# A graph network on one core: straight-line programs, a plan for the dense tiles, states kept undivided, one-byte edge keys

## The edit

- The loops of four steps are gone: every engine's program is written out, from one list of pairs (edge step, dense tile).
- The list places the 196 dense tiles anew: nine in the lead-in, one after each of the last nine of the 14 groups of one-hots, two after the count, one with each step of pass one, four after it, 77 spread over the 100 steps of pass two, and four after that.
- The 256 target numbers of a step, loaded for every step into all lanes (128 KB), are replaced by one-byte ranks within the tile, computed by TensorE in the lead-in, and loaded once for all passes.
- Passes one and two store the sums as VectorE writes them, without ScalarE's copy that divided them by the degree; the selection matrix of passes two and three carries 1/degree instead.
- The table is laid out in rows of four counts, so that its scan has other steps; the x gathers of the first four steps are issued ahead of the table. Some small work per step is done once for all steps.

```diff
+LEAD_GROUPS = range(5, 14)
+LEAD = len(LEAD_GROUPS) + 2
+EVERY = STEPS + 1
+GAP = 4
...
-        def walk(eng, step):
-            groups, g = (3 * STEPS + SLOTS) // SLOTS, 0
-            while g < groups:
-                same = [kinds(SLOTS * g + p) for p in range(SLOTS)]
-                e = g + 1
-                while e < groups and [kinds(SLOTS * e + p) for p in range(SLOTS)] == same:
-                    e += 1
-                if e - g == 1:
-                    for p in range(SLOTS):
-                        step(SLOTS * g + p, g, p, same[p])
-                else:
-                    with eng.Fori(g, e) as i:
-                        for p in range(SLOTS):
-                            step(SLOTS * i + p, i, p, same[p])
-                g = e
...
+        def plan():
+            dense, steps = iter(range(LEAD, DENSE + 4)), []
+            def both(e):
+                steps.append((e, next(dense)))
+            def alone(n):
+                for _ in range(n):
+                    steps.append((-1, next(dense)))
+            for e in range(STEPS):
+                both(e)
+                if e % EVERY == EVERY - 1:
+                    alone(1)
+            for _ in range(GAP):
+                both(None)
+            left = DENSE - LEAD - len(steps) - GAP
+            for j in range(STEPS):
+                more = (j + 1) * left // STEPS > j * left // STEPS
+                steps.append((STEPS + j, next(dense) if more else None))
+            for _ in range(GAP):
+                both(None)
+            alone(4)
+            steps.extend((e, None) for e in range(2 * STEPS, EDGES))
+            steps.extend((None, None) for _ in range(GAP))
+            return steps
...
+        def width(es, d):
+            return 12 if edge_pass(es[2]) == 1 else 10 if edge_pass(es[0]) == 1 else 4 if is_dense(d) else 0
+        NO_EDGES = (None,) * 5
+        def run_steps(step):
+            chain, es = LEAD, NO_EDGES
+            for e, d in plan():
+                if e != -1:
+                    es = (e, *es[:4])
+                now = NO_EDGES if e == -1 else es
+                step(now, d, chain)
+                chain += width(now, d) > 0
...
+            for d in range(4):
+                load(d)
+            sp.wait_ge(ranks_ready, 1)
+            sp.dma_start(rank_rows.rearrange("a (h t m) -> t (a h) m", h=2, m=P), ranks8[:, :, :]).then_inc(ranks_st, 16)
+            sp.wait_ge(ranks_st, 16)
+            sp.dma_start(keys[:, :], rank_rows.broadcast_to([P, TILES * P])).then_inc(keys_ld, 16)
+            for d in range(4, LEAD):
+                load(d)
+                store(d - 4)
...
-                    wait(S_ready, s1)
-                    sp.dma_start(drow[:, p, :], row_ends[:, bass.ds(edge_row, 2 * P)].broadcast_to([P, 2 * P]))\
-                        .then_inc(drow_ld[p], 16)
...
+            def gather_x(e):
+                for j in range(4):
+                    gather(xe[:, e % SLOTS, j, :], x, idx_ends_sb[:, e, j:j + 1], xe_ld[e % SLOTS])
+            def step(es, d, c):
+                e, k = es[0], edge_pass(es[0])
+                if k:
+                    p = e % SLOTS
                 if k == 1:
-                    wait_past(pool, xe_ld[p], 64 * i)
-                    wait_past(pool, tg_ld[p], 32 * i)
-                    pool.wait_ge(norm_done, s + 1)
-                    wait_past(pool, ox_st[p], 16 * i)
+                    if e == 0:
+                        for early_e in range(SLOTS):
+                            gather_x(early_e)
+                        pool.wait_ge(s_table, 16)
+                        pool.wait_ge(s_rep, 1)
+                    pool.wait_ge(norm_done, e + 1)
+                    wait_past(pool, ox_st[p], 16 * turns(e))
                     for u in range(2):
-                        gather(tg[:, p, u, :], node_table, idx_ends_sb[:, s, u:u + 1], tg_ld[p])
-                    for j in range(4):
-                        gather(xe[:, p, j, :], x, idx_ends_sb[:, s, j:j + 1], xe_ld[p])
+                        gather(tgs[:, 2 * e + u, :], node_table, idx_tab[:, e, u:u + 1], tg_ld[p])
+                    if e >= SLOTS:
+                        gather_x(e)
...
+                if e == STEPS:
+                    slots_and_weights()
+                if k:
+                    if e == 0:
+                        dve.wait_ge(keys_ld, 16)
+                    dve.wait_ge(ps_ready, 2 * e + 2)
+                    t = 2 * (e % STEPS)
+                    if k == 1:
+                        v.tensor_tensor(S[:, e % SLOTS, :, :], keys[:, t * P:(t + 2) * P].rearrange("p (u e) -> p u e", u=2),
+                                        colkey[:, t:t + 2].rearrange("p (u a) -> p u a", a=1).broadcast_to([P, 2, P]),
+                                        ALU.is_equal).then_inc(S_ready, 1)
+                    else:
+                        for u in range(2):
+                            last = v.tensor_scalar(S[:, e % SLOTS, u, :], keys[:, (t + u) * P:(t + u + 1) * P],
+                                                   colkey[:, t + u:t + u + 1], weight[:, t + u:t + u + 1],
+                                                   ALU.is_equal, ALU.mult)
+                        last.then_inc(S_ready, 1)
...
+            def update(e, k, q):
+                p, t, b = e % SLOTS, 2 * (e % STEPS), pse[2 * (e % 2):2 * (e % 2) + 2]
+                if k == 1:
+                    wait_past(dve, v_st[1][p], 16 * turns(e))
+                if k == 2:
+                    if e == STEPS:
+                        dve.wait_ge(dinv_ready, STEPS)
+                        v.tensor_tensor(inv_all[:, :], dinv_all[:, :], dinv_all[:, :], ALU.mult).then_inc(root_ready, 1)
+                        v.reciprocal(root_all[:, :], dinv_all[:, :]).then_inc(root_ready, 1)
+                        dve.wait_ge(root_ready, 2)
+                    dve.wait_ge(v_st[1][p], 16 * GS)
+                    wait_past(dve, v_st[2][p], 16 * turns(e))
+                if k > 1:
+                    dve.wait_ge(own_ld[p], 16 * ((e - STEPS) // SLOTS + 1))
+                if k == 2:
+                    v.tensor_copy(vout[:, p, :, D + 1], own[:, p, :, D])
+                if k == 3:
+                    wait_past(dve, ttp_ready, 2 * (e % STEPS) - 2)
+                    v.tensor_copy(al[:, q3(e), :, 0:2], own[:, p, :, D:R])
+                    v.tensor_copy(al[:, q3(e), :, 2], root_all[:, t:t + 2])
+                for u in range(2):
+                    if u == 1 and e % STEPS == STEPS - 1:
+                        dve.wait_ge(ps_ready, 2 * e + 8 + 2)
+                    else:
+                        dve.wait_ge(carry_ready, 2 * e + 2 + u)
+                    to = t1[:, e % 2, u, 0:D + 1] if k == 3 else vout[:, p, u, 0:D + 1]
+                    mine = hd if k == 1 else own
+                    scale = rs[:, q, 10 + u:11 + u] if k == 1 else inv_all[:, t + u:t + u + 1]
+                    last = v.scalar_tensor_tensor(to, mine[:, p, u, 0:D + 1], scale, b[u][:, 0:D + 1], ALU.mult, ALU.add)
+                last.then_inc(sums_used, 1)
...
+            def onehots(c):
+                dve.wait_ge(oh_used, c + 1)
+                v.tensor_scalar(ohi[:, c % RING, :], iota[:, 0:HALF], hilof[:, 0, c:c + 1], None, ALU.is_equal)
+                v.tensor_scalar(olo[:, c % RING, :], iota[:, 0:2 * P], hilof[:, 1, c:c + 1], None, ALU.is_equal)\
                     .then_inc(oh_ready, 1)
-            with dve.Fori(0, HT // RING) as i:
-                for j in range(RING):
-                    onehots(i, j, RING * i + j)
...
+            def ranks():
+                dve.wait_ge(s_rank, 1)
+                v.tensor_copy(ranks8[:, :, :], bank[7][0:STEPS, 0:2 * P].rearrange("t (h m) -> t h m", h=2))\
+                    .then_inc(ranks_ready, 1)
+                link(v.tensor_copy(colkey[:, :], bank[4][:, 0:TILES]))
+                link(v.scalar_tensor_tensor(colkey[0:1, :], parted[0:1, :], -2.0 * P, bank[4][0:1, 256:256 + TILES],
+                                            ALU.mult, ALU.add))
...
+            for g in range(GROUPS):
+                for c in range(RING * g, RING * (g + 1)):
+                    onehots(c)
+                if g == 1:
+                    flags()
+                if g == 3:
+                    biases()
+                if g == 4:
+                    ranks()
+                if g == 5:
+                    inner_keys()
+                if g in LEAD_GROUPS:
+                    step(NO_EDGES, LEAD_GROUPS.index(g), LEAD_GROUPS.index(g))
...
+            count4 = hist[:, :].rearrange("p (s j) -> p s j", j=4)
+            v.tensor_reduce(rowsum[:, :], count4, mybir.AxisListType.X, ALU.add).then_inc(s_hist, 1)
+            v.tensor_copy(tab[:, :, :, 0], count4)
...
+            for n in range(8):
+                frm, to, d = n % 2, 1 - n % 2, 1 << n
+                link(v.tensor_tensor(run[:, to, P:P + DENSE], run[:, frm, P:P + DENSE], run[:, frm, P - d:P + DENSE - d], ALU.add))
```

(176 more changed lines are left out.)

727 lines of the change are left out of this document (336 added, 391 removed).

## The program it belongs to

```python
h = relu(layernorm(x))
for W, b in ((W1, b1), (W2, b2), (W3, b3)):      # edges plus one self loop per node
    deg = segment_sum(1, dst);  norm = rsqrt(deg)[src] * rsqrt(deg)[dst]
    h = segment_sum((h @ W)[src] * norm, dst) + b
x = x + h
h = relu(layernorm(x))
x = x + h @ zeros(256, 256).at[src, dst].set(edge_weight)   # indices over 255 are dropped
```

## Baseline

| what | before |
|---|---|
| median of three runs | 2018.74 us (2018.67 to 2019.35) |
| the profiled execution, its own time | 2019.09 us |
| its span in the trace | 2017.4 us |
| TensorE busy | 1710.4 us (85%) |
| VectorE busy | 1582.6 us (78%) |
| ScalarE busy | 1246.6 us (62%) |
| GpSimd busy | 1176.5 us (58%) |
| DMA moved | 560.20 MB, mean 278 GB/s |

### Its profile

How to read it: one execution, slowest core, us unless ns; L and a number is a source line. 1 busy time by engine, 2 the same in 40 slices (tenths; PEclk the granted TensorE clock), 3 DMA queues, 4 the chain that set the end, 5 groups by cost and what they waited for, 6 DMA issues and landing times.

```text
span 2017.4 us, 44809 instructions
## 1 busy us (share of the span) xinstructions
PE 1710.4 (85%) x8540; PEld 1350.7 (67%) x8540; DVE 1582.6 (78%) x6398; ACT 1246.6 (62%) x3076; POOL 1176.5 (58%) x1222
## 2 busy tenths in 40 slices
PE   8947888888788888859999999999968888887886
PEld 3336666666666666648888888888756667676764
DVE  9968999999999999968898889999745555555553
ACT  0038888888898888867888888888722222222221
POOL 0057777777777777723333333333357777777775
PEclk9969999999999999989999999999979999999998
DMA  0049999999999999988999999999967767676774
GB/s 28 0 142 306 332 339 318 343 332 331 330 338 327 332 329 335 338 286 298 340 342 352 342 347 341 355 353 349 318 202 213 218 215 225 212 222 212 222 216 130
DMA packets 257820, 560.20 MB, mean 278 GB/s; under 512 B 45509, under 2 KB 86125, under 8 KB 257778
## 3 DMA queue, kind: packets, MB, share of 16 engines
q1 hardware_dynamic: 188690, 405.44, 60.8%
q0 software_dynamic: 54400, 128.11, 21.1%
q10 hardware_dynamic: 14688, 26.23, 3.5%
HBM read 328.01 MB, written 235.25 MB: 279 GB/s over the span
## 4 chain that ended last, share of the span: by engine, by line
PE 30%; POOL 19%; DMA 17%; issue 13%; DVE 12%; ACT 7%; SPq 1%; ACTq 0%; DVEq 0%; POOLq 0%
PE bank L1061 13%; DMA xin<-in_x 6%; POOL msg L463 5%; POOL xe L463 5%; PE bank L1078 5%; POOL out L506 5%; DMA msg<-states,idx_slots 5%; DMA xe<-in_x,idx_ends_sb 4%; PE bank L1050 3%; POOL tg L463 3%; ACT xn L894 2%; PE bank L1007 2%; DVE osb L637 2%; DVE st L650 2%; PE bank L1122 2%
## 5 line engine op out<-in xcount | busy, mean ns | idle before, releaser
L1061 PE MATMUL bank<-W,hT 128*128 128x256 f32 x3136 | 751.1, 383 | 0.0
L463 POOL DMA_INDIRECT msg<-states,idx_slots x400 | 391.4, 978 | 470.2 <-PE bank L1078 323.1
L1061 PEld LDWEIGHTS bank<-W,hT 128*128 128x128 f32 x3136 | 603.6, 192 | 89.2 <-issue 1.1
L1078 PE MATMUL bank<-msg,S 128*128 128x258 f32 x1200 | 378.9, 398 | 109.3 <-ACT msg L870 67.1
L463 POOL DMA_INDIRECT xe<-in_x,idx_ends_sb x400 | 378.4, 946 | 121.9 <-issue 118.2
L894 ACT ACTIVATE xn<-xin,nb,rs 128x256 f32<-128x256 f32 x784 | 406.6, 589 | 69.1 <-DVE nb L729 66.9
L870 ACT ACTIVATE msg<-bank 1x258 f32<-1x258 f32 x597 | 221.1, 370 | 363.1 <-DMA msg<-states,idx_slots 215.4
L1078 PEld LDWEIGHTS bank<-msg,S 128*128 128x128 f32 x1200 | 214.3, 193 | 177.1 <-issue 107.2
L650 DVE BATCH_NORM_STATS2 st<-xin 128x6 f32<-128x256 f32 x784 | 274.5, 413 | 34.6 <-DMA xin<-in_x 33.2
L637 DVE TENSOR_TENSOR osb<-bank,xin 128x512 f32<-128x512 f32 x392 | 269.9, 688 | 38.8 <-PE bank L1061 33.2
L463 POOL DMA_INDIRECT tg<-node_table,idx_ends_sb x200 | 191.3, 957 | 171.1 <-DMA node_table<-tab 110.4
(11 more groups left out here) (134 smaller groups left out, 1901.2 us busy)
## 6 DMA issues: line engine op xcount, KB each, us to landing
xin<-in_x SPq DMA_DIRECT2D x196, 512.0 KB
out<-osb SPq DMA_DIRECT2D x196, 512.0 KB
states<-vout SPq DMA_DIRECT2D x200, 258.0 KB, 5.7
own<-states SPq DMA_DIRECT2D x200, 258.0 KB
drow<-in_row_ends SPq DMA_DIRECT2D x300, 128.0 KB
states<-msg SPq DMA_DIRECT2D x100, 258.0 KB, 6.6
own_x<-xe ACTq DMA_DIRECT2D x100, 256.0 KB
xe<-own_x SPq DMA_DIRECT2D x100, 256.0 KB, 3.3
```

The costliest lines, as they stand in the source:

```text
L463: pool.indirect_dma_start(out=to, out_offset=None, in_=table, in_offset=bass.IndirectOffsetOnAxis(ap=index, axis=0), bounds_check=bound, o ...
L1061: last = t.matmul(mm[k][:, j * D:(j + 1) * D], hT[:, q, k, o:o + P], W123[:, c, :], start=False, stop=j == 1 and c == DC - 1)
L1078: t.matmul(pse[2 * q + u][:, 0:R], S[:, p, u, :], msg[:, p, u, :], start=True, stop=True)\
```

## On the chip

The edit saved 1.7% of the run time.

The changed kernel takes 1984.92 us (median of four runs, 1983.18 to 1985.61) where the kernel before takes 2019.05 us beside it: a ratio of 0.9829, 95% interval 0.9812 to 0.9846. On two further chips the kernel before took 2011.78 and 2013.96 us; on the second of these the changed kernel took 1984.05 us, ratio 0.9853 (0.9835 to 0.9871). The gain is thus 30 to 34 us, depending on the chip.

The account below looks back on a forecast made before the run. GpSimd was taken to pace passes one and three, TensorE pass two, with its DMA also full. Lead-in 170 + pass one 730 + pass two with gaps and tail 558 + pass three 528 = 1986 us, called 1988; range 1960 to 2016.

Parts of the forecast that it names:

- Pass one is paced by GpSimd, 1.25 us a gather, and falls by 20 us: Pass one: GpSimd's gathers set the pace; with 16 x gathers issued ahead, about 584 x 1.25 = 730 us, 20 less.
- The key loads and ScalarE's copies are not on the path: Pass one: key loads and ScalarE's update copies vanish, yet only the 16 early gathers shorten it, to about 730 us.
- Pass two with gaps and tail falls by 65 us: Pass two, both gaps and tail: 19 of 96 dense tiles and key loads go, 623 us falls to 558.
- The lead-in grows by 54 us: Before pass one: nine dense tiles, some 5 us each, and 8 us more move the first table gather from 116 to 170.
- flags, ranks and biases: Lead-in: this added work was put at about 8 us before the first table gather.
- Pass three stays near 528 us for its 400 instructions: Pass three: GpSimd sets the pace, 1.32 us an instruction, four a step, so it stays near 528 us.
- The slower rival: Lead-in runs to 200 us and straight programs starve TensorE in pass two, losing its 65 us: near 2040 us; slower 0.11.

## Looking back

### Why the prediction came out near, and where it was off

The prediction said 1988 us (1960 to 2016), faster, and 1984.92 us was measured. Its picture of the stages held; its sizes were off by up to 16 us and cancelled: the lead-in took 15.6 us less than forecast, pass one 8.6 us more, pass two with its gaps and the tail 4.9 us more. That the sum came within 3 us is luck.

The main cause of the outcome: the change sheds 50 us between pass one and the first scatter (622.0 to 572.0 us), mostly because 85 dense tiles instead of 96 fall into that stretch, 77 of them in steps of pass two, and a step takes 5.63 us with a tile, TensorE's time, and 2.50 without (11 x 3.13 = 34 of the 50); and it pays as much back in the lead-in, 38.3 us longer, 34 of them for the nine tiles placed there. So the tiles that moved bring nothing on net, and the gain comes from the rest: pass one falls by 12.7 us, the stretch from the first scatter to the end by 9.1 us (528.0 to 518.9), and 16 of the 50 us are more than the count of tiles gives. Of these three a run isolates the first: with the 16 early gathers of x put back behind the table, pass one takes 750.5 us instead of 738.6, and the kernel 1997.2 us where the changed one took 1984.9 and 1984.1 on other chips. The places of the tiles are worth little: without the nine tiles among the one-hots the kernel is faster, 1976.2 us against 1984.1 on one chip, and without the eight tiles in the gaps it takes 1986.0 us, nearly the same.

Point by point:

- *Pass one is paced by GpSimd, 1.25 us a gather, and falls by 20 us.* Right in kind; it fell by 12.7 us. With the 16 gathers back in their steps it took 750.5 us, as before. The step that was mis-sized: 16 x 1.25 us was taken whole, but after the early start the queue stands still for 8.35 us ahead of the fifth step's table gathers, waiting for ScalarE's normalised rows, a wait that the kernel before does not have; 20 less 8 is 12.
- *The key loads and ScalarE's copies are not on the path.* Right for the steps: with both put back, GpSimd issues as many gathers in the same stretches of passes one and two (400 in 500 us and 114 in 280) while the DMA moves 334 and 352 GB/s instead of 316 and 327. They still cost 4 us of span, 3.5 of it in the gap ahead of pass two.
- *Pass two with gaps and tail falls by 65 us.* Pass two and the gaps fell by 58.9. The forecast took 460 us from the DMA's bytes and rounded it up to 480; pass two measured 478.6, but its pace is TensorE's, as the prediction itself had said, so that the number fits is luck. The DMA fell to 327 GB/s, and 77 x 5.63 + 23 x 2.50 = 491 us is the sum that the steps show, with the last steps running on into the gap. The growth of the gap behind pass two by 12.9 us was not priced on its own; without the eight tiles in the gaps that gap is 10 us shorter.
- *The lead-in grows by 54 us.* This term was mis-sized by 16 us. A tile was priced at 5 us; it takes VectorE, which paces the lead-in, 4.14 us, and taking nine out shortens the lead-in by 34 us, 3.8 each. The 8 us for flags, ranks and biases were too many: without the nine tiles the first table gather comes at 119.9 us, 3.8 later than before.
- *Pass three stays near 528 us for its 400 instructions.* To the end it stayed at 545 us, but as two changes that cancel: its first scatter comes 26.0 us after its first gather instead of 17.1 (21.1 without the eight tiles in the gaps, which TensorE still works on then), and its steady part takes 507.4 instead of 516.7 us. Key loads put back into pass three alone left 507.3 us, so they are not the reason. The traces point to VectorE: in the kernel before, 31 scatters of 178 take 1.11 to 1.60 us, 9.4 us above 1.0 in all, and each of them ends 1.28 to 1.30 us after VectorE begins the selection matrix S, at that time a comparison of two tensors; in the changed kernel, where S is made from one tensor and numbers per lane, no scatter takes over 1.09 us. No run isolates it, and S is not told apart from the small VectorE instructions right behind it, which changed too.
- *The slower rival: the lead-in runs to 200 us, and straight programs starve TensorE.* Not seen. The lead-in ended at 154.4 us, and a step with a tile is 5.63 us in both kernels.

With tiles, gathers, loads and copies all undone and the programs straight, the kernel took 2000.2 us, so 13.7 of the 29.9 us on that chip remain with the rest of the change. Passes one and two show no sign that written-out programs as such are faster (750.8 against 751.3 us, 5.63 us a step in both); the traces point to the steps without a tile, now spread over pass two (604.7 us from pass one to the first scatter, against 622.0, where two tiles fewer give 6 of the 17), and to pass three's shorter scatters (509.8 us from first to last, against 516.7). That split is read from traces and not isolated by a run, so the cause of nearly half the gain is argued and not shown.

### What to carry to other kernels

Price a piece of work in the stage where it stands and in the stage where it goes, each by the step with it minus the step without it: a tile was worth 3.1 us in a stage that TensorE paced and cost 3.8 us in one that VectorE paced, although ScalarE and the DMA were mostly idle there (13 of 40 us, a share of 0.27). A stage that one queue paces gives back what is taken from that queue, less what the queue then waits for: 16 gathers moved ahead of it, 20 us of its time, brought 12 to 13, while all loads and copies taken off the full engines beside it in passes one and two brought 4 to 7. A gap between stages is not free room by itself: eight tiles taken out of the two gaps shortened these and pass three by 28 us, and lengthened pass two by 29.

### What the runs showed of the hardware

GpSimd's row gathers come every 1.25 us (about 0.95 us each and 0.30 us between) at 316 GB/s of DMA traffic as at 334 (400 of them in 500 us of pass one both times). In the lead-in, while VectorE makes one-hots, 11 of the 16 early ones took 1.27 to 1.77 us instead.

In the kernel before, GpSimd's scatters could be held up by VectorE: of 38 that began between 0.30 us before and 0.18 us after the start of VectorE's 0.40 us comparison S, 31 ended 1.28 to 1.30 us after that start and took 1.11 to 1.60 us, where the others took about 1.0.

The written-out programs fetch more: 182 instruction packets of 2.08 MB (73 with 1.20 MB and 109 with 0.88 MB) instead of 42 of 0.42 MB. The Trainium skill, "Runtime: NRT & Kernel Launch", section "Instruction fetch mechanics", says that an engine streams a sequential program by itself with the cost mostly hidden, and that a taken branch out of the loaded window stalls. The first agrees with the 5.63 us a step here; of the second no run shows anything, since the loops of four steps had the same 5.63 us from step to step.

The kernel before took 2019.1, 2011.8 and 2014.0 us on three chips, the changed one 1984.9 and 1984.1 on two of them: differences of a few us between kernels were only read on one chip, or stage by stage.
